# One load buffer fewer and one low-part buffer more in a three-pass graph kernel; the second normalisation group measured earlier

## The chip, the core and the metric

The kernel runs on one core of a Trainium2 chip. The metric is the device time of the program in microseconds (us); lower is better. Five engines work in parallel, each in the order of its own program and joined by semaphores: TensorE (PE, matrix products, with its weight loads shown as PEld), VectorE (DVE), ScalarE (ACT), GpSimd (POOL) and SyncE (SP), whose queue issues nearly all DMA transfers. On-chip data is held in 128 partitions.

## The reference

The input is `x` (4096 x 128) and a square matrix `adj` (4096 x 4096), both float32. What is computed, cut to what matters:

```python
t_eff  = clip(t[0], 1e-8, None)
x_spec = einsum('nk,nc->kc', adj, x)                       # pass 0
coefs  = exp(-evals * t_eff)[:, None]
y      = einsum('nk,kc->nc', adj, coefs * x_spec)          # pass 1
x1     = layernorm(x + y)
d      = rowsum(adj) ** -0.5                               # 0 where infinite
h      = (d[:, None] * adj * d[None, :]) @ x1              # pass 2
out    = layernorm(x1 + (h @ W.T + b))
```

## The kernel before, in words

The matrix is read three times (passes 0, 1 and 2), each time as 64 units of 1 MB (128 partitions x 2048 elements). A unit u runs from 0 to 191; passes 1 and 2 begin with units 64 and 128. Each pass ends with 8 PSUM banks of 128 x 512 that hold its result, one for each group of 512 nodes.

Float32 products are made from two parts. For every unit, ACT copies the loaded data into a rounded high part (`split_high`), DVE subtracts it from the data to give the low part (`split_low`), and TensorE makes twelve matmuls: low part of the stationary operand by high, high by high, high by low. The stationary operand is split in the same way (`stat_high_part` on ACT, `stat_low_part` on DVE; group G = 8 * pass + g).

The buffers form rings, which are what the change resizes:

- `raw` (RAWS = 7) holds what is loaded. SP issues the load of unit u once DVE has made the low part of unit u - RAWS.
- `high` (HIGHS = 6): ACT may write unit u's high part once TensorE has finished unit u - 6.
- `low` (LOWS = 5): DVE may write unit u's low part once TensorE has finished unit u - LOWS.

DVE's program is written by hand, with the extra work placed at fixed units. At the end of pass 1 a loop over k = 0 to 7 makes the low part of unit 120 + LOWS + k (in the code `PASS + LAST + LOWS + k`) and then handles bank k of pass 1's result: for k < 2 it adds the residual from PSUM (`add_residual`), for the others it transposes 32 x 32 blocks out of PSUM (`turn_blocks`). In between stand the moments of a group's layer norm (`row_stats`: four `bn_stats`, four `bn_aggr`, one add), its scale factors (`scales`, which wait for POOL's reciprocal root) and, at k = 4, `stat_low_part(16)`, the low part of the first stationary operand of pass 2. TensorE's first matmul of unit 128 waits for that one, in `bank_products`: `if k == 0: pe.wait_ge(stat_ready, G + 1)`.

ACT's program has the counterpart: it evacuates banks 0 and 1, and after the high part of unit 128 comes `scale(0)`, which waits for `scales(0)` of DVE, writes the scaled node rows, and splits their high part; only then comes the high part of unit 129. In pass 2 ACT's `scale(1)` stands behind the high part of unit 134 and `scale(2)` behind that of unit 143, followed by `normalise(2)` and the high part of unit 144.

The transposed blocks (6 banks of each pass) change partitions through 16 small DMA transfers of 96 KB, in two sets of 8 (`move_blocks`). SP's program puts the sets at fixed distances from the pass's start counted with RAWS:

```python
if u - 2 * PASS - RAWS in (5, 6):
    move_blocks(1, ...)      # waits until all 6 banks are transposed
load(u)
```

At the end, `layer(k)` closes bank k of pass 2 (scale, add, moments), with one of the last low parts ahead of each.

Of the kernel before, what the change touches and what calls it, by code (L numbers as in the profile page):

```python
# [5 lines left out]
def spectral_gcn_kernel(  # L6
# [36 lines left out]
    BANKS = 8  # L43
    BANK = N // BANKS
    GROUP = BANK // P
    GROUPS = TILES // GROUP
# [3 lines left out]
    PASS = TILES * HALVES  # L50
    UNITS = 3 * PASS
    LAST = PASS - BANKS
    RAWS = 7
    HIGHS = 6
    LOWS = 5
    STATS = 2
    EVACS = 3
    NORMS = 2 * GROUPS
# [31 lines left out]
    def loaded_count(u, p):  # L90

        return 16 * sum(loads(v) > p for v in range(u % RAWS, u + 1, RAWS))

# [5 lines left out]
    with ctx:  # L99
# [5 lines left out]

        raw = [sb(f"raw{s}", [P, UNIT]) for s in range(RAWS)]
        high = [sb(f"high{s}", [P, UNIT], fp32r) for s in range(HIGHS)]
# [42 lines left out]
        stat_ready = sem("stat_ready")  # L150
# [7 lines left out]
        bank_read = sem("bank_read")  # L158
# [6 lines left out]
        var_ready = sem("var_ready")  # L165
# [31 lines left out]
        def spectrum(g):  # L197

            if g == 1:
                return evac[TURNED].rearrange("p (m c) -> p m c", m=GROUP)  # L200
            return scaled[:, :, :]
# [378 lines left out]
        def _(dve):  # L580
# [41 lines left out]
            def by_block(rows):  # L622
                return rows.rearrange("p m (q r) -> p q m r", q=QUADS)

            def read_spectrum(k):
                if k < TURNED:
                    dve.wait_ge(turned, k + 1)
                    dve.tensor_tensor(spectrum(k), group_tiles(psum[k][:, :]), per_tile(coefs, k), ALU.mult)\
                        .then_inc(bank_read, 1)
                else:  # L630
                    dve.wait_ge(blocks_moved, 16 * MOVES)
                    dve.tensor_tensor(by_block(spectrum(k)), moved[:, :, k - TURNED],  # L632
                                      coefs[:, tiles_of(k)].unsqueeze(1).unsqueeze(3)
                                      .broadcast_to([P, QUADS, GROUP, BLOCK]), ALU.mult).then_inc(bank_read, 1)
# [21 lines left out]
            def scales(c):  # L656
                dve.wait_ge(rstd_ready, c + 1)
                last = dve.scalar_tensor_tensor(out=shift[:, c, :], in0=moments[:, c, :, 0], scalar=-1.0,  # L658
                                                in1=rstd[:, c, :], op0=ALU.mult, op1=ALU.mult)
                if c < GROUPS:  # L660
                    dve.tensor_tensor(d_rstd[:, c, :], rstd[:, c, :], d_inv[:, tiles_of(c)], ALU.mult)
                    step_done(last)
                    last = dve.tensor_tensor(d_shift[:, c, :], shift[:, c, :], d_inv[:, tiles_of(c)], ALU.mult)  # L663
                last.then_inc(scales_ready, 1)
# [107 lines left out]
            for k in range(BANKS):  # L772
                u = PASS + LAST + LOWS + k
                split_low(u)
                if k < TURNED:
                    add_residual(k)
                else:
                    turn_blocks(1, k)
                if k == 0:
                    dve.wait_ge(bank_read, BANKS + 1)  # L780
                    row_stats(0).then_inc(var_ready, 1)
                if k == 1:
                    scales(0)
                if k == 4:
                    stat_low_part(2 * GROUPS)
                if k == 6:
                    dve.wait_ge(bank_read, BANKS + 2)
                    row_stats(1).then_inc(var_ready, 1)
            dve.wait_ge(small_loaded, 16)
            for u in range(2 * PASS + LOWS, ends[0] + LOWS + 1):  # L790
                split_low(u)
                h = (u - 2 * PASS) // BANKS
                g = h + 1
                if u == 2 * PASS + 2 * BANKS:
                    stat_low_part(2 * GROUPS + 2)
                if u % BANKS == (2 if g == 2 else 0) and 1 < g < GROUPS - 1:
                    add_residual(g)
                if u % BANKS == (3 if g == 2 else 1) and 1 < g < GROUPS - 1:
                    dve.wait_ge(bank_read, BANKS + g + 1)
                    row_stats(g).then_inc(var_ready, 1)  # L800
                if u == 2 * PASS + LAST - BANKS - 1:
                    add_residual(GROUPS - 1)
                if u == 2 * PASS + LAST - BANKS:
                    dve.wait_ge(bank_read, 2 * BANKS)
                    row_stats(GROUPS - 1).then_inc(var_ready, 1)
                if u % BANKS == (5 if g < 3 else 4) and g < GROUPS - 1:
                    scales(g)
                if u == 2 * PASS + LAST - BANKS + 3:
                    scales(GROUPS - 1)
                if u % BANKS == (6 if g < 3 else 5) and g < GROUPS:  # L810
                    add_bias(h)
                if u % BANKS == 7 and g != 2 and g < GROUPS - 1:
                    stat_low_part(2 * GROUPS + g)
                if u == 2 * PASS + LAST - 3:
                    stat_low_part(3 * GROUPS - 1)
# [73 lines left out]
```

## Time and profile before

| what | us |
|---|---|
| median of 3 runs | 553.04 (552.28 to 553.08) |
| the profiled execution | 549.3 |
| its span, first to last instruction | 547.5 |
| TensorE busy | 535.6 (98%), 2396 matmuls |
| VectorE busy | 508.7 (93%), 550 instructions |
| ScalarE busy | 438.9 (80%) |
| DMA | 209.26 MB, mean 382 GB/s |

A unit of twelve matmuls takes TensorE 2.72 us; DVE's subtraction of a whole unit takes 2.29 us (2.20 from one start to the next where they follow each other), ACT's copy 1.92 us (1.80). Busy shares are averages over stages that have different limits, so the rows below are taken by stage.

### The profile page before, as it was taken

How to read it: one execution, taken by the hardware profiler on the slowest of the kernel's cores; microseconds unless marked ns; L12 is line 12 of the kernel's file. 1: busy time of each engine (PE TensorE's matmuls, PEld its weight loads, DVE VectorE, ACT ScalarE, POOL GpSimd, SP SyncE). 2: the span in 40 equal slices, each digit the busy share in tenths (PEclk: the TensorE clock that was granted, in tenths of full speed). 3: DMA queues.
4: the chain of work that ended last, by engine and by line, in shares of the span. 5: the costliest groups of instructions: out<-in, count | busy, mean ns of one | idle time of the engine just before them, and what ended most of it. 6: DMA issues, size and time to landing. Idle time of an engine off the chain costs nothing.

```text
span 547.5 us, 6668 instructions
## 1 busy us (share of the span) xinstructions
PE 535.6 (98%) x2396; PEld 442.7 (81%) x2396; DVE 508.7 (93%) x550; ACT 438.9 (80%) x536; POOL 50.7 (9%) x26
## 2 busy tenths in 40 slices
PE   6999999999999999999999999999999999999995
PEld 4788888888888888888888888888888888888884
DVE  5999988898899887999999998998999999999997
ACT  6999988778776856877777777959889798889664
POOL 0000000000000000220000000220220220220353
PEclk9999999999999999999999999999999999999999
DMA  8999999999999999999999999999999999999312
GB/s 335 417 421 419 418 420 419 418 420 422 418 420 421 402 249 418 420 422 421 422 420 422 421 422 421 421 365 294 420 419 422 417 414 393 384 388 411 157 61 94
DMA packets 32961, 209.26 MB, mean 382 GB/s; under 512 B 4000, under 2 KB 4896, under 8 KB 8736
## 3 DMA queue, kind: packets, MB, share of 16 engines
q1 hardware_dynamic: 32208, 207.59, 94.2%
q10 hardware_dynamic: 720, 1.25, 0.6%
q8 instruction: 19, 0.31, 0.2%
q14 instruction: 14, 0.11, 0.1%
HBM read 203.57 MB, written 2.10 MB: 376 GB/s over the span
## 4 chain that ended last, share of the span: by engine, by line
PE 92%; DVE 5%; DMA 1%; issue 1%; ACT 1%; POOL 0%; POOLq 0%; DVEq 0%; ACTq 0%
PE bank L476 20%; PE bank L467 20%; PE bank L470 20%; PE bank L425 11%; PE bank L434 10%; PE bank L430 10%; DVE low L594 2%; DVE nodes L675 1%; DVE stats L649 1%; DMA nodes<-in_x_dram 1%; DVE moments L652 0%; POOL rstd L571 0%; PE bank L526 0%; ACT high L284 0%; PE bank L449 0%
## 5 line engine op out<-in xcount | busy, mean ns | idle before, releaser
L594 DVE TENSOR_TENSOR low<-raw,high 128x2048 fp32r<-128x2048 f32 (+1 forms) x264 | 441.0, 1707 | 27.6 <-ACT high L280 14.1
L284 ACT ACTIVATE high<-raw 128x2048 fp32r<-128x2048 f32 x128 | 240.9, 1910 | 41.6 <-DMA raw<-in_adj_t_dram 32.9
L280 ACT ACTIVATE high<-raw 128x512 fp32r<-128x512 f32 (+1 forms) x136 | 136.2, 1003 | 23.6 <-DMA raw<-in_adj_dram 23.4
L476 PE MATMUL bank<-low,stat_high 128*128 128x512 f32 x508 | 136.9, 391 | 0.0
L467 PE MATMUL bank<-high,stat_low 128*128 128x512 f32 x508 | 135.9, 389 | 0.0
L470 PE MATMUL bank<-high,stat_high 128*128 128x512 f32 x508 | 135.8, 389 | 0.0
L467 PEld LDWEIGHTS bank<-high,stat_low 128*128 128x128 f32 x508 | 95.3, 188 | 20.0
L470 PEld LDWEIGHTS bank<-high,stat_high 128*128 128x128 f32 x508 | 95.3, 188 | 19.9
L476 PEld LDWEIGHTS bank<-low,stat_high 128*128 128x128 f32 x508 | 94.6, 188 | 19.5 <-DVE low L594 0.4
L425 PE MATMUL bank<-high,stat_high 128*128 128x512 f32 x248 | 79.0, 393 | 5.6 <-ACT high L280 5.6
L434 PE MATMUL bank<-low,stat_high 128*128 128x512 f32 x248 | 78.9, 393 | 0.0
L430 PE MATMUL bank<-high,stat_low 128*128 128x512 f32 x248 | 78.8, 392 | 0.0
L571 POOL TENSOR_TENSOR rstd<-var_eps,minus_half 128x4 f32<-128x4 f32 x15 | 40.9, 2725 | 263.6 <-DVE var_eps L654 263.6
L425 PEld LDWEIGHTS bank<-high,stat_high 128*128 128x128 f32 x248 | 47.0, 190 | 15.7 <-issue 5.3
L434 PEld LDWEIGHTS bank<-low,stat_high 128*128 128x128 f32 x248 | 46.9, 189 | 11.1 <-DVE low L594 1.2
L430 PEld LDWEIGHTS bank<-high,stat_low 128*128 128x128 f32 x248 | 47.0, 189 | 9.6
L338 ACT ACTIVATE nodes<-nodes,shift,rstd 128x128 f32<-128x128 f32 x62 | 25.5, 481 | 5.4 <-DVE shift L658 4.5
L568 POOL TENSOR_TENSOR row_pow<-row_safe,minus_half 128x32 f32<-128x32 f32 x1 | 7.4, 7422 | 227.5 <-DVE row_safe L766 227.5
L328 ACT ACTIVATE scaled<-nodes,d_shift,d_rstd 128x128 f32<-128x128 f32 x32 | 13.2, 483 | 16.1 <-DVE d_shift L663 16.1
L280 ACT ACTIVATION_READ_ACCUMULATOR high<-raw 128x1 f32 x136 | 25.2, 185 | 0.0
L313 ACT ACTIVATE evac<-bank 128x512 f32<-128x512 f32 x11 | 6.5, 594 | 9.4 <-PE bank L476 6.9
L301 ACT ACTIVATE stat_high<-scaled 128x512 fp32r<-128x512 f32 x15 | 9.5, 634 | 5.2 <-DVE scaled L632 3.5
(68 smaller groups left out, 135.8 us busy)
## 6 DMA issues: line engine op xcount, KB each, us to landing
raw<-in_adj_t_dram SPq DMA_DIRECT2D x128, 1024.0 KB, 11.7
raw<-in_adj_dram SPq DMA_DIRECT2D x61, 1024.0 KB, 14.1
moved<-blocks SPq DMA_DIRECT2D x32, 96.0 KB, 5.4
nodes<-in_x_dram SPq DMA_DIRECT2D x7, 256.0 KB, 14.4
out_dram<-nodes SPq DMA_DIRECT2D x7, 256.0 KB, 2.0
raw<-in_adj_dram SPq DMA_DIRECT2D x3, 512.0 KB, 8.1
raw<-in_adj_dram SPq DMA_DIRECT2D x2, 256.0 KB, 3.7
raw<-in_adj_dram ACTq DMA_DIRECT2D x2, 256.0 KB, 5.4
```

Source lines behind the costliest of these rows:

```text
L280: act.activation(high[u % HIGHS][:, cols], raw[u % RAWS][:, cols], ACT.Copy, accum_out=row_parts[:, tile:tile + 1, h * HALF_BANKS + p])\
L284: act.activation(high[u % HIGHS][:, cols], raw[u % RAWS][:, cols], ACT.Copy)\
L328: last = act.activation(scaled[:, m, :], nodes[:, g * GROUP + m, :], ACT.Identity, bias=d_shift[:, g, m:m + 1], scale=d_rstd[:, g, m:m + 1])
L338: last = act.activation(rows, rows, ACT.Identity, bias=shift[:, c, m:m + 1], scale=rstd[:, c, m:m + 1])
L425: pe.matmul(psum[h * HALF_BANKS + q][:, :], s_high, a_high[:, cols], start=(tile == 0), stop=False)
L430: pe.matmul(psum[h * HALF_BANKS + q][:, :], s_low, a_high[:, cols], start=False, stop=False)
L434: mm = pe.matmul(psum[h * HALF_BANKS + q][:, :], s_high, a_low[:, cols], start=False, stop=False)
L467: pe.matmul(psum[k][:, :], s_low[:, m, :], a_high[:, cols], start=(g == 0 and m == 0), stop=False)
L470: pe.matmul(psum[k][:, :], s_high[:, m, :], a_high[:, cols], start=False, stop=False)
L476: mm = pe.matmul(psum[k][:, :], s_high[:, m, :], a_low[:, cols], start=False, stop=(g == GROUPS - 1 and m == GROUP - 1))
L571: pool.tensor_tensor(rstd[:, c, :], var_eps[:, c, :], minus_half[:, 0:GROUP], ALU.pow)\
L594: dve.tensor_tensor(low[u % LOWS][:, cols], raw[u % RAWS][:, cols], high[u % HIGHS][:, cols].bitcast(fp32), ALU.subtract).then_inc(low_rea ...
```

## The change

Three edits. RAWS goes from 7 to 6 and LOWS from 5 to 6, so that a buffer of 8 KB per partition moves from one ring to the other. `row_stats(1)` goes from k = 6 to k = 3 in the loop at the end of pass 1, and `scales(1)` from behind unit 133's low part to k = 6. `read_spectrum` in pass 1 gets one more wait.

```diff
-    RAWS = 7
+    RAWS = 6
     HIGHS = 6
-    LOWS = 5
+    LOWS = 6
...
                     dve.wait_ge(blocks_moved, 16 * MOVES)
+                    dve.wait_ge(stat_ready, GROUPS + k)
...
                 if k == 1:
                     scales(0)
+                if k == 3:
+                    dve.wait_ge(bank_read, BANKS + 2)
+                    row_stats(1).then_inc(var_ready, 1)
                 if k == 4:
                     stat_low_part(2 * GROUPS)
                 if k == 6:
-                    dve.wait_ge(bank_read, BANKS + 2)
-                    row_stats(1).then_inc(var_ready, 1)
+                    scales(1)
...
-                if u % BANKS == (5 if g < 3 else 4) and g < GROUPS - 1:
+                if u % BANKS == (5 if g == 2 else 4) and 1 < g < GROUPS - 1:
                     scales(g)
```

Since every place in DVE's loop is counted from LOWS, and every place of the small transfers from RAWS, the new sizes also move instructions. On DVE, at the start of the loop at the end of pass 1 (the first row is the low part of unit 125), before:

```order
L594 TENSOR_TENSOR low0<-raw6,high5 128x2048
L640 TENSOR_TENSOR nodes<-bank0,nodes 128x512
L649 BN_STATS stats<-nodes 128x6 x4
L652 BN_AGGR moments<-stats 128x2 x4
L654 TENSOR_SCALAR var_eps<-moments 128x4
L594 TENSOR_TENSOR low1<-raw0,high0 128x2048
```

and after:

```order
L594 TENSOR_TENSOR low5<-raw5,high5 128x2048
L594 TENSOR_TENSOR low0<-raw0,high0 128x2048
L641 TENSOR_TENSOR nodes<-bank0,nodes 128x512
L650 BN_STATS stats<-nodes 128x6 x4
L653 BN_AGGR moments<-stats 128x2 x4
L655 TENSOR_SCALAR var_eps<-moments 128x4
```

The low part of unit 126 now stands ahead of bank 0's residual instead of behind its moments, and so does every later low part with respect to the step of its k.

Further on in the same loop, on DVE, from k = 2. Before, the rows begin with the low part of unit 127:

```order
L594 TENSOR_TENSOR low2<-raw1,high1 128x2048
L619 STREAM_TRANSPOSE blocks<-bank2 128x4x128
L594 TENSOR_TENSOR low3<-raw2,high2 128x2048
L619 STREAM_TRANSPOSE blocks<-bank3 128x4x128
L594 TENSOR_TENSOR low4<-raw3,high3 128x2048
L619 STREAM_TRANSPOSE blocks<-bank4 128x4x128
L601 TENSOR_TENSOR stat_low0<-scaled,stat_high0 128x512
L594 TENSOR_TENSOR low0<-raw4,high4 128x2048
```

and after, with the low part of unit 128:

```order
L594 TENSOR_TENSOR low2<-raw2,high2 128x2048
L619 STREAM_TRANSPOSE blocks<-bank2 128x4x128
L594 TENSOR_TENSOR low3<-raw3,high3 128x2048
L619 STREAM_TRANSPOSE blocks<-bank3 128x4x128
L650 BN_STATS stats<-nodes 128x6 x4
L653 BN_AGGR moments<-stats 128x2 x4
L655 TENSOR_SCALAR var_eps<-moments 128x4
L594 TENSOR_TENSOR low4<-raw4,high4 128x2048
L619 STREAM_TRANSPOSE blocks<-bank4 128x4x128
L601 TENSOR_TENSOR stat_low0<-scaled,stat_high0 128x512
```

The subtraction that TensorE's unit 128 waits for (`stat_low0<-scaled`) has group 1's moments and one more low part (that of unit 130) ahead of it.

On SP, at the start of pass 1 (64 loads of pass 1 begin with the row of 9 or 8), the difference is

```order
-L228 DMA raw<-in_adj_t_dram 128x2048 x9
+L228 DMA raw<-in_adj_t_dram 128x2048 x8
 L236 DMA moved<-blocks 32x768 x8
 L228 DMA raw<-in_adj_t_dram 128x2048
```

Both sets of small transfers now stand one load earlier in SP's program. The same holds at the start of pass 2, where 66 loads separate them from these: the first set stands ahead of the load of unit 139, where that load stood ahead of it.

## Rows read from the trace of the kernel before

**Rows 1.** Stretch, length; busy us (count) of PE, PEld, DVE, ACT, POOL; PEclk, DMA, GB/s.

```profile
30.00:170.00 140.00, 140.00 (x619) 115.94 (x618) 129.26 (x110) 119.62 (x210) 0.00 (x0) 1.00 1.01 419
...
205.00:330.00 125.00, 125.00 (x552) 103.20 (x551) 117.61 (x68) 96.94 (x55) 7.42 (x1) 1.00 1.01 421
```

**Rows 2.** The same view, and below it DVE's waits from 400 to 545 us.

```profile
397.10:538.30 141.20, 141.20 (x656) 117.70 (x655) 140.21 (x212) 116.48 (x119) 30.76 (x11) 1.00 0.83 337
```

```profile
DVE shift L658 <- POOL rstd L571: 0.3, 2, 0.2
```

**Rows 3.** Timeline at the end, TensorE and DVE: start, us, engine, line, operation.

```profile
535.12 1.05 PE L526 MATMUL bank<-small_sb,evac 128*128 128x128 f32 x8
```

```profile
537.26 1.12 DVE L675 SCALAR_TENSOR_TENSOR nodes<-bank,d_inv,nodes 128x128 f32<-128x128 f32 x4
```

**Rows 4.** Timeline at the start of pass 1: SP, ACT, weight loads.

```profile
197.98 5.61 SPq L228 DMA_DIRECT2D raw<-in_adj_t_dram  x6
```

```profile
208.34 1.92 ACT L284 ACTIVATE high<-raw 128x2048 fp32r<-128x2048 f32 x1 [3.60 <-DMA raw<-in_adj_t_dram]
```

```profile
212.63 0.53 PEld L476 LDWEIGHTS bank<-low,stat_high 128*128 128x128 f32 x3 [0.41 <-DVE low L594]
```

**Rows 5.** DVE's timeline at the end of pass 1.

```profile
341.29 0.68 DVE L640 TENSOR_TENSOR nodes<-bank,nodes 128x512 f32<-128x512 f32 x1
...
346.88 2.29 DVE L594 TENSOR_TENSOR low<-raw,high 128x2048 fp32r<-128x2048 f32 x1
...
352.53 2.25 DVE L594 TENSOR_TENSOR low<-raw,high 128x2048 fp32r<-128x2048 f32 x1
...
355.33 0.65 DVE L601 TENSOR_TENSOR stat_low<-scaled,stat_high 128x512 fp32r<-128x512 f32 x1
355.89 2.28 DVE L594 TENSOR_TENSOR low<-raw,high 128x2048 fp32r<-128x2048 f32 x1
...
358.73 2.25 DVE L594 TENSOR_TENSOR low<-raw,high 128x2048 fp32r<-128x2048 f32 x1
...
361.53 0.83 DVE L649 BATCH_NORM_STATS2 stats<-nodes 128x6 f32<-128x128 f32 x4
...
362.89 2.29 DVE L594 TENSOR_TENSOR low<-raw,high 128x2048 fp32r<-128x2048 f32 x1
365.10 0.71 DVE L619 STREAM_TRANSPOSE blocks<-bank 128x512 f32<-128x512 f32 x1
```

**Rows 6.** ACT's timeline there, and TensorE's first matmuls of unit 128.

```profile
339.48 1.91 ACT L284 ACTIVATE high<-raw 128x2048 fp32r<-128x2048 f32 x1
...
347.27 1.63 ACT L328 ACTIVATE scaled<-nodes,d_shift,d_rstd 128x128 f32<-128x128 f32 x4
...
349.47 3.71 ACT L284 ACTIVATE high<-raw 128x2048 fp32r<-128x2048 f32 x2
```

```profile
358.80 1.07 PE L467 MATMUL bank<-high,stat_low 128*128 128x512 f32 x4
```

**Rows 7.** Timeline of SP, ACT and DVE at the start of pass 2.

```profile
361.00 4.53 SPq L228 DMA_DIRECT2D raw<-in_adj_t_dram  x2
365.83 5.77 SPq L236 DMA_DIRECT2D moved<-blocks  x8
```

```profile
388.93 1.92 ACT L284 ACTIVATE high<-raw 128x2048 fp32r<-128x2048 f32 x1 [0.56 <-DMA raw<-in_adj_t_dram]
391.39 1.65 ACT L328 ACTIVATE scaled<-nodes,d_shift,d_rstd 128x128 f32<-128x128 f32 x4 [0.54 <-DVE d_shift L663]
...
395.16 5.51 ACT L284 ACTIVATE high<-raw 128x2048 fp32r<-128x2048 f32 x3
```

```profile
397.09 2.29 DVE L594 TENSOR_TENSOR low<-raw,high 128x2048 fp32r<-128x2048 f32 x1 [0.72 <-ACT high L284]
```

**Rows 8.** Busy time by stretch at the start and at the end of the span.

```profile
5.00:9.00 4.00, 3.65 (x9) 2.82 (x10) 2.05 (x4) 2.34 (x9) 0.00 (x0) 1.00 1.02 402
```

```profile
541.00:547.50 6.50, 0.71 (x4) 0.52 (x4) 3.45 (x18) 2.53 (x6) 1.62 (x3) 0.81 0.34 121
```

## The prediction

> **What bounds the kernel now.** I read the busy times by stretch first, then what DVE waits for, then the timelines of the two places where a pass begins. TensorE is busy for all of each long stretch, from 30 to 170 us and from 205 to 330 [rows 1], and from 397 to 538 [rows 2]: to there its twelve matmuls per unit set the pace. The reader should not stop at that. In passes 0 and 1 the DMA share is 1.01 as well [rows 1]: the transfers run without a pause, a little faster than TensorE (1.049 MB at 421 GB/s is 2.49 us for a unit against 2.72), and feed a lead that grows slowly. And from 397 us to the end DVE has no idle time either: busy 140.2 of 141.2 us, the only waits behind 400 us and before the last rows being 0.3 us for POOL [rows 2]. At the end it is DVE that is late: TensorE has delivered bank 6 at 535.12 + 1.05 = 536.2, and DVE comes to it at 537.26 [rows 3]. So **the end is set by DVE, 1.1 us behind TensorE**, and the time follows from the moment at which DVE's unbroken run begins. That is the low part of unit 144 at 397.09, which waited for ACT [rows 7]. Whatever moves this start moves the end one for one; only if it comes over 1.1 us earlier does TensorE take over.
>
> **Passes 0 and 1, one load buffer fewer.** The load of a unit is issued one low part (about 2.5 us) later. It costs nothing as long as the queue doesn't run dry. The six remaining buffers less the two that ACT and DVE are working on leave four transfers queued, some 10 us of work. I take 0, with a transfer of 2.5 us as the other end.
>
> At the start of pass 1 SP has other work as well. Before, six loads follow the second set of small transfers, the first (unit 74) at 197.98 [rows 4]; now unit 73 is issued there, and 74 behind it. But the queue holds the same bytes up to and with unit 74 in both orders, and if it never pauses 74 lands when it did: ACT had waited 3.6 us for it until 208.34, and TensorE lost 0.41 us to its low part at 212.63 [rows 4]. Unit 73 then lands one load's 2.49 us before 74, at 205.9; 1.9 for ACT and 2.3 for DVE make 210.1, and TensorE wants it one unit (2.72) before 212.2, at 209.5. That is 0.6 us late, in place of the 0.4 of now and not on top of it. I take 0, and up to 2.5 for a queue that did pause.
>
> The added wait for `stat_ready` is for something DVE itself did six low parts earlier: 0. What is queued behind it is DVE's whole program, so its bound is a few tenths for six waits.
>
> **The sixth low buffer.** It can only help where DVE waits for TensorE. There the high part, which keeps its six buffers, is next: it ends 1.9 us after TensorE frees a buffer, so most of a unit's lead (2.7 us) is not to be had, 0.8 us at best, and DVE then stands before unit 126, whose high part ends at 339.48 + 1.91 = 341.39 [rows 6] because ACT must evacuate bank 0 first. So DVE begins its loop at 341.4 with a low part still to make, where before it began at 341.29 without one [rows 5].
>
> **The chain at the start of pass 2**, step by step.
> - Low part of unit 126: 2.2 us, to 343.6. Then what before filled 341.29 to 346.88 [rows 5], 5.6 us, with one low part, two residuals, one set of moments, POOL's root and `scales(0)`: to 349.2. It was 346.9: **+2.3**.
> - ACT's `scale(0)` waits for that. It began at 347.27, now 349.2, and unit 129's high part follows 2.2 us later: start 349.47 before [rows 6], 351.4 now, ready at 353.3.
> - DVE makes low part 128 and the transposition (2.8 us, as 352.53 to 355.33 [rows 5]) by 352.0, then waits 1.3 us for that high part. Low part 129 and transposition from 353.3: 2.8, to 356.1. Group 1's moments: 361.53 to 362.89 [rows 5] is 1.4, to 357.5. Low part 130 and transposition: 355.89 to 358.73 is 2.8, to 360.3. `stat_low_part(16)`: 0.65, done at 361.0. Before, it was done at 355.98.
> - TensorE wanted it at 358.80 [rows 6]. The slack of 2.8 us is used up, and **TensorE stands for 2.2 us**. Of the 5.0 us by which it is late, 2.2 are the extra low part, 1.4 the moments and 1.3 the wait behind `scale(0)`.
> - DVE goes on at 360.9: low part and transposition twice (358.73 to 361.53 is 2.8), 366.5; `scales(1)`, a new place, 0.3 (no wait for the root: the moments lie 9 us back); low part 133, 2.2; the last transposition, 0.7: **369.7, before 365.10 + 0.71 = 365.8** [rows 5].
>
> **What is queued behind it.** SP issues the small transfers once that last transposition is done. Before, the second of two loads (unit 139) went out at about 365.2, then the first set at 365.83 [rows 7]. Now the set comes first, at 369.7, and load 139 behind it. From then the queue works without a pause until unit 143, on the same bytes (two sets, five loads) in both orders, but it begins 369.7 - 365.2 = **4.5 us** later. Unit 143 landed at 388.93, when ACT's wait for it ended [rows 7]; now 393.4. ACT's copy takes 1.8 from start to start, and `scale(2)` stood 0.54 us for DVE [rows 7], which has nothing to do meanwhile, so this wait is absorbed: scale at 395.2. From there to unit 144's high part is 395.16 - 391.39 = 3.8 [rows 7]: 399.0, before 395.16. So low part 144 begins **3.8 us later**, at 400.9.
>
> **The sum.** DVE's 141 us of unbroken work follow, with the same instructions and no idle time that could give any of it back. TensorE is 2.2 us later, less than 3.8, so it is not what DVE waits for; and DVE's lead at unit 144's low part shrinks by 1.6, not to zero (it was ready at 399.4, and wanted 16 units and eight matmuls behind 358.80, at 404.1). The end is 3.8 us later: 549.3 becomes 553.1 in the profiled execution. The median of the runs lies 3.7 us above that execution's own time, so I put the sum on it in proportion: 553.04 x 553.1 / 549.3 = **556.9 us**. The earlier moments were to spare ACT its wait before `scale(1)`; that wait does shrink, but what ends last there is the DMA queue.
>
> **The rivals.**
> 1. *Nothing queues.* The lead at the end of pass 1 absorbs the new order, as it would if ACT's and DVE's steps were shorter than these rows say by 2 us, and DVE keeps what the sixth buffer and the earlier moments spare it, such as the 0.72 us at 397.09 [rows 7]. Then DVE is early, and TensorE's 1.1 us [rows 3] is the most that can be won, about half in fact since the last half bank ends with TensorE: 552.5. Against it: the slack was 2.8 us, and one low part and one set of moments alone are 3.6. Chance 0.12, half of it below -0.2%.
> 2. *Only TensorE's stall counts.* If the small transfers aren't what holds unit 143, DVE makes up its delay in the idle time before 397 us, and the end moves by TensorE's 2.2 us less the up to 1.1 that DVE had lagged: 554.1 to 555.2. It decides if unit 143 lands before 391. Chance 0.13.
> 3. *The load queue runs dry with six buffers* at the start of pass 1: up to 2.5 us on TensorE there, which shifts everything behind it: 557.5 to 559.4. For it: the 3.6 us wait for a load [rows 4]. Chance 0.12.
> 4. *The clock falls in the stall.* At the start, nine matmuls took 3.65 us, 0.43 each, against 0.227 later; the granted clock's mean in the last 6.5 us is 0.81, below 2.4 GHz, with TensorE idle for most of it [rows 8]. A stall of 2.2 us that ended with nine such matmuls would cost TensorE another 1.8 us; 4.0 in all against DVE's 3.8, so the end moves to about 557.3. The Trainium skill ("TensorE: Matmul & The Clock Gate", HAM oscillation) holds that a long idle gap puts the engine back to half rate; the last stretch's row agrees. The stalls in the body of this trace (the largest 0.41 us) are too short to show it. Chance 0.05.
> 5. *The edits cancel out*: a delay at unit 128 of about the 1.1 us by which DVE trails, made up before 397 us. 553.0, chance 0.05.
>
> My forecast has 0.53. For the range I keep rivals 2 to 4: **554.2 to 559.2**. A measurement of this kernel tells about 0.2% (1.1 us) from no change, so: faster 0.06, same 0.11, slower 0.83.
>
> **What would show it.** TensorE idle for about 2 us at unit 128, put down to DVE `stat_low`; that instruction ending near 361; a wait of DVE for ACT's high part near 353; the first set of small transfers of pass 2 issued near 369.7; ACT's waits for loads up to 393; the low part of unit 144 at about 401 with hardly a wait behind it; no more lost at 212 us than 0.4. I am wrong if TensorE passes unit 128 without a stall, or if DVE is idle between 401 and 540.

## The result and the profile after

| what | before | after |
|---|---|---|
| median of 8 runs each, taken together, us | 550.44 (548.90 to 553.08) | 555.37 (553.97 to 556.32) |
| the profiled execution, us | 549.3 | 556.3 |
| its span, us | 547.5 | 554.1 |
| mean granted clock of TensorE | 0.998 | 0.996 |

The ratio after to before is 1.0087, with a 95% interval of 1.0062 to 1.0111: the change costs 0.9%, about 4.8 us. The forecast was 556.9 us beside a before of 553.04, a ratio of 1.0070. The two profiled executions lie further apart (7.0 us) than the medians (4.9): the traced execution of after is the slowest of its eight, and every difference of two traces below is to be read with that. The base matters as much: the three runs from which the forecast's 553.04 came are the slowest three of the eight of before. In the four later series of the kernel before (11 to 29 runs each) the medians are 549.2 to 549.9 us, with 13 of 91 runs above 551.5; beside those, 555.37 us would be 5.5 to 6.2 us more, a ratio of 1.010 to 1.011.

The start of pass 1, answering to [rows 4]: SP's loads, ACT and the weight loads that waited.

```profile
198.06 17.28 SPq L228 DMA_DIRECT2D raw<-in_adj_t_dram  x9
198.92 1.92 ACT L284 ACTIVATE high<-raw 128x2048 fp32r<-128x2048 f32 x1 [3.68 <-DMA raw<-in_adj_t_dram]
205.75 1.92 ACT L284 ACTIVATE high<-raw 128x2048 fp32r<-128x2048 f32 x1 [4.91 <-DMA raw<-in_adj_t_dram]
208.24 1.92 ACT L284 ACTIVATE high<-raw 128x2048 fp32r<-128x2048 f32 x1 [0.58 <-DMA raw<-in_adj_t_dram]
210.04 0.77 PEld L476 LDWEIGHTS bank<-low,stat_high 128*128 128x128 f32 x4 [0.49 <-DVE low L594]
```

Unit 73 arrives at 205.75 and unit 74 at 208.24, where before 74 arrived at 208.34. The one wait of TensorE is 0.5 us for unit 73 instead of 0.4 for unit 74. Nothing is lost here.

The end of pass 1, answering to [rows 5]: DVE's timeline.

```profile
341.66 2.29 DVE L594 TENSOR_TENSOR low<-raw,high 128x2048 fp32r<-128x2048 f32 x1 [0.91 <-ACT high L284]
...
349.18 0.17 DVE L659 SCALAR_TENSOR_TENSOR shift<-moments,rstd 128x4 f32<-128x4 f32 x1 [0.30 <-POOL rstd L571]
...
353.73 2.29 DVE L594 TENSOR_TENSOR low<-raw,high 128x2048 fp32r<-128x2048 f32 x1 [1.35 <-ACT high L284]
...
356.57 0.83 DVE L650 BATCH_NORM_STATS2 stats<-nodes 128x6 f32<-128x128 f32 x4
...
360.78 0.65 DVE L601 TENSOR_TENSOR stat_low<-scaled,stat_high 128x512 fp32r<-128x512 f32 x1
...
369.42 0.71 DVE L619 STREAM_TRANSPOSE blocks<-bank 128x512 f32<-128x512 f32 x1
```

The chain runs as it was added up: loop begun at 341.7 (forecast 341.4), scale factors of group 0 at 349.2 (349.2), a wait of 1.35 for ACT's high part (1.3), `stat_low` done at 361.4 (361.0), the last transposition done at 370.1 (369.7).

ACT and TensorE there, answering to [rows 6], and below them two stretches by busy time, the first of them with the granted clock (PEclk) of the matmuls behind the stall.

```profile
349.58 1.65 ACT L328 ACTIVATE scaled<-nodes,d_shift,d_rstd 128x128 f32<-128x128 f32 x4 [2.04 <-DVE d_shift L664]
```

```profile
361.48 1.93 PE L467 MATMUL bank<-high,stat_low 128*128 128x512 f32 x4 [2.34 <-DVE stat_low L601]
363.21 1.91 PE L470 MATMUL bank<-high,stat_high 128*128 128x512 f32 x4
364.91 1.18 PE L476 MATMUL bank<-low,stat_high 128*128 128x512 f32 x4
```

```profile
361.40:366.00 4.60, 4.52 (x13) 3.57 (x14) 4.60 (x4) 1.05 (x1) 0.00 (x0) 0.63 0.79 285
...
370.00:376.00 6.00, 6.00 (x28) 4.95 (x27) 6.00 (x6) 6.00 (x8) 0.00 (x0) 1.00 0.51 136
```

TensorE waits 2.3 us for `stat_low`, as forecast (2.2). But then four matmuls take 1.93 us where four took 1.07 [rows 6]: nine of them run 0.43 us apart, at the lower of the two clock levels, and the mean of the stretch is 0.63. Rival 4 had put 0.05 on that. The second row is for the next step: from 370 to 376 us the DMA engines are busy for 0.51 of the time.

The start of pass 2, answering to [rows 7]: SP, ACT, DVE.

```profile
370.16 6.06 SPq L236 DMA_DIRECT2D moved<-blocks  x8
376.26 0.58 SPq L228 DMA_DIRECT2D raw<-in_adj_t_dram  x1
376.94 5.20 SPq L236 DMA_DIRECT2D moved<-blocks  x8
```

```profile
388.08 1.92 ACT L284 ACTIVATE high<-raw 128x2048 fp32r<-128x2048 f32 x1 [3.71 <-DMA raw<-in_adj_t_dram]
...
396.00 1.92 ACT L284 ACTIVATE high<-raw 128x2048 fp32r<-128x2048 f32 x1 [1.03 <-DMA raw<-in_adj_t_dram]
397.83 1.64 ACT L328 ACTIVATE scaled<-nodes,d_shift,d_rstd 128x128 f32<-128x128 f32 x4
...
401.58 3.70 ACT L284 ACTIVATE high<-raw 128x2048 fp32r<-128x2048 f32 x2
```

```profile
385.77 0.69 DVE L644 TENSOR_TENSOR nodes<-moved,nodes 128x512 f32<-128x512 f32 x1 [3.46 <-DMA moved<-blocks]
...
403.51 2.29 DVE L594 TENSOR_TENSOR low<-raw,high 128x2048 fp32r<-128x2048 f32 x1 [3.26 <-ACT high L284]
```

The first set goes out at 370.2, in its place. Unit 143's load, though, is there at 396.0 and not at 393.4; from it to the start of unit 144's high part it is 5.6 us, as forecast. So low part 144 begins at 403.5, **6.4 us later than before and not 3.8**.

From there to the end, answering to [rows 2]: busy time by stretch, and DVE's waits from 404 to 546 us.

```profile
403.50:544.90 141.40, 139.49 (x645) 115.53 (x644) 140.26 (x212) 117.20 (x119) 28.80 (x11) 1.00 0.84 338
```

```profile
DVE shift L659 <- POOL rstd L571: 0.3, 2, 0.2
```

And at the end, answering to [rows 3]: TensorE, DVE, and DVE's last instruction.

```profile
541.99 1.16 PE L526 MATMUL bank<-small_sb,evac 128*128 128x128 f32 x8 [0.28 <-ACT evac L313]
```

```profile
543.83 1.12 DVE L676 SCALAR_TENSOR_TENSOR nodes<-bank,d_inv,nodes 128x128 f32<-128x128 f32 x4
...
551.40 0.43 DVE L852 TENSOR_TENSOR nodes<-nodes,rstd 128x256 f32<-128x256 f32 x1 [0.46 <-POOL rstd L576]
```

DVE works for 140.3 of 141.4 us again, and bank 6's closing step comes 543.83 - 537.26 = 6.6 us later. TensorE has idle time now (139.5 busy), because it waits for DVE's results. The chain that ended last says the same: TensorE holds 52% of it and DVE 24%, since from 403.5 us on it lies on DVE, but for one piece through TensorE and ACT from 505 to 515 us. (In the kernel before TensorE holds 92%.)

```profile
PE 52%; DVE 24%; DMA 8%; issue 8%; ACT 3%; SPq 3%; POOL 1%; POOLq 0%; DVEq 0%; ACTq 0%
```

### The profile page after: what moved, and what is told of

Its sections match the earlier page's. It is cut to its first block, busy times and chain, and to the rows that moved or that the text cites. A ratio compares the mean times of both kernels' runs of the same rounds, so it can differ in the third digit from the quotient of the medians.

```text
span 554.1 us, 6673 instructions
## 1 busy us (share of the span) xinstructions
PE 538.2 (97%) x2396; PEld 444.1 (80%) x2396; DVE 508.9 (92%) x550; ACT 439.3 (79%) x536; POOL 48.8 (9%) x26
## 4 chain that ended last, share of the span: by engine, by line
PE 52%; DVE 24%; DMA 8%; issue 8%; ACT 3%; SPq 3%; POOL 1%; POOLq 0%; DVEq 0%; ACTq 0%
DVE low L594 16%; PE bank L425 9%; PE bank L434 9%; PE bank L430 9%; PE bank L476 9%; PE bank L467 8%; PE bank L470 8%; DMA raw<-in_adj_dram 4%; DMA raw<-in_adj_t_dram 4%; DVE stats L650 2%; ACT high L284 2%; SPq L236 2%; POOL rstd L571 1%; DVE moments L653 1%; DVE nodes L676 1%
## 5 line engine op out<-in xcount | busy, mean ns | idle before, releaser
L571 POOL TENSOR_TENSOR rstd<-var_eps,minus_half 128x4 f32<-128x4 f32 x15 | 38.9, 2596 | 272.2 <-DVE var_eps L655 272.2
```

The source lines that it names most:

```text
L571: pool.tensor_tensor(rstd[:, c, :], var_eps[:, c, :], minus_half[:, 0:GROUP], ALU.pow)\
```

## The experiments

Two theories were held against each other. **Theory C** is the prediction's: the end follows the start of low part 144, which follows the last transposition, the small transfers and the loads behind them. **Theory S** is rival 2's: the end follows TensorE's stall at unit 128. The table has, from one trace each, TensorE's wait for `stat_low` at unit 128, the start of low part 144, the start of DVE's last instruction, and what lies between those two; the ratio to the kernel before is from the timed runs, with its 95% interval. The traces differ by up to 1 us in when pass 1 ends (kernel 3's by 2.3), so single starts compare to about that; the second table takes this out.

| kernel | wait at 128 | low part 144 | last | between | ratio |
|---|---|---|---|---|---|
| before | 0 | 397.09 | 544.81 | 147.7 | 1 |
| after | 2.3 | 403.51 | 551.40 | 147.9 | 1.0087 (1.0062 to 1.0111) |
| 1: after, `stat_low` at k = 3 | 0 | 401.46 | 549.32 | 147.9 | 1.0071 (1.0044 to 1.0098) |
| 2: after, moments back at k = 6 | 0.9 | 400.93 | 548.80 | 147.9 | 1.0061 (1.0039 to 1.0084) |
| 3: after, DVE's old order | 0 | 401.73 | 549.46 | 147.7 | 1.0027 (1.0004 to 1.0050) |
| 4: before, `stat_low` late | 2.7 | 397.42 | 546.98 | 149.6 | 1.0053 (1.0033 to 1.0072) |
| 5: before, last transposition late | 0 | 400.56 | 548.34 | 147.8 | 1.0044 (1.0030 to 1.0059) |
| 6: after, transfers one load later | 2.4 | 400.05 | 547.92 | 147.9 | 1.0058 (1.0036 to 1.0080) |
| 7: before, moments early | 0 | 396.12 | 543.90 | 147.8 | 1.0007 (0.9981 to 1.0032) |
| 8: before, six load buffers | 0 | 397.79 | 545.55 | 147.8 | 1.0021 (1.0005 to 1.0037) |
| 9: the two buffers exchanged, all else as before | 0 | 400.38 | 548.11 | 147.7 | 1.0028 (1.0009 to 1.0046) |
| 10: before, `normalise(2)` late | 0 | 396.8 | 544.53 | 147.7 | 0.9974 (0.9955 to 0.9993) |
| 11: after once more | 2.35 | 403.00 | 550.85 | 147.9 | one execution |
| 12: after, `normalise(2)` late | 2.3 | 400.96 | 549.09 | 148.1 | 1.0084 (1.0067 to 1.0102) |

The column to read first is "between": 147.7 to 148.1 us in all but kernel 4. Wherever low part 144 begins, the end comes that much later, with a stall at unit 128 or without. The step ahead of it is as steady: low part 144 begins 7.5 us after unit 143's arrival in the changed kernel (both executions) and in kernels 1, 2, 3, 5, 6, 8 and 9. It is 8.2 us in the kernel before, 6.7 in kernel 10 and 6.0 in kernel 12.

The second table sets the traces beside the timed runs. The first row is how much later than in the kernel before low part 144 begins, less what the trace is later (or sooner) already at TensorE's first matmul of unit 127 (356.07 us before). The second is the kernel's median less that of the kernel before in the same series.

| us | after | 1 | 2 | 3 | 4 | 5 | 6 | 7 | 8 | 9 | 10 | 12 |
|---|---|---|---|---|---|---|---|---|---|---|---|---|
| low part 144 later by | 6.2 (kernel 11: 5.6) | 5.2 | 4.2 | 2.3 | 0.3 | 2.9 | 2.7 | -0.5 | 1.7 | 3.0 | -0.3 | 4.3 |
| median later by | 4.9 | 4.9 | 4.3 | 2.3 | 3.7 | 2.7 | 3.0 | -0.4 | 0.8 | 2.1 | -0.7 | 4.5 |

But for kernel 4, whose end is set by TensorE, and the changed kernel, whose own series had the slow runs of before in it, the two rows agree within 1 us.

**1. The stall taken away.**

```diff
                 if k == 3:
+                    stat_low_part(2 * GROUPS)
                     dve.wait_ge(bank_read, BANKS + 2)
                     row_stats(1).then_inc(var_ready, 1)
-                if k == 4:
-                    stat_low_part(2 * GROUPS)
```

> The changed kernel with one edit: the low part of the first stationary operand of pass 2 (stat_low_part(16)) goes to the front of step k = 3, ahead of group 1's moments and of unit 130's low part. It then ends near 356.5 us, before TensorE wants it at about 359. Both theories: no stall at unit 128, granted clock 1.00 there. They differ in the end. Theory S (TensorE's stall and its half-rate stretch set the end): 4.4 us come back and the time is within 1 us of the kernel before. Theory C (the end is set by DVE's unbroken run from unit 144's low part, held by the late last transposition, the small transfers and the load of unit 143): the last transposition still ends at 370, unit 144's low part starts at 402 to 403.5, and the time stays 4 to 5 us above before.

TensorE passes unit 128 without waiting, and the time stays at 1.0071, inside the interval of the changed kernel. Theory S had the time within 1 us of the kernel before; it is 4.9 us above by the medians. Low part 144 began at 401.46, which is 402.3 with pass 1's earlier end taken out, and 402 to 403.5 was expected. TensorE gets its wait back later, at unit 144:

```profile
404.42 1.21 PE L467 MATMUL bank<-high,stat_low 128*128 128x512 f32 x4 [2.74 <-DVE stat_low L601]
```

**2. The moments put back.**

```diff
-                if k == 3:
-                    dve.wait_ge(bank_read, BANKS + 2)
-                    row_stats(1).then_inc(var_ready, 1)
                 if k == 4:
                     stat_low_part(2 * GROUPS)
                 if k == 6:
-                    scales(1)
+                    dve.wait_ge(bank_read, BANKS + 2)
+                    row_stats(1).then_inc(var_ready, 1)
...
+                if u == 2 * PASS + LOWS:
+                    scales(1)
```

> The changed kernel with group 1's moments back at k = 6 and its scale factors behind unit 134's low part, as before; the buffers as in the change. stat_low_part(16) then ends 1.4 us sooner, near 360. Both: a stall of 0.9 to 1.2 us in place of 2.5, with little or no stretch at half rate behind it. The moments stand ahead of the last transposition in either place, so that one still ends near 370. Theory S: 1.5 to 3.5 us come back. Theory C: at most 0.5 us comes back, the time stays 4 us or more above before.

The stall shrinks by the 1.4 us that the moments take, to 0.9, and the ratio by less than its interval. The rest of the stall is the extra low part and the wait for ACT's high part, which is 1.35 us here too, less the slack of 2.8. One expectation missed: at most 0.5 us was to come back, but low part 144 begins 1.4 to 2.0 us sooner than in the changed kernel's two executions, with pass 1's end taken out. Of that, 0.3 us is `scales(1)`, which no longer stands ahead of the last transposition, and 0.7 to 1.1 us is the first set, which SyncE issued in 4.96 us and not in 5.70 or 6.06. The moments stand ahead of the last transposition in both placings, and so cost it nothing.

**3. DVE's program placed as before, with the new buffers.**

```diff
+    LEAD = 5
...
-                u = PASS + LAST + LOWS + k
+                u = PASS + LAST + LEAD + k
```

(The other places on DVE that count from LOWS likewise, and the moments back at k = 6.)

> Six load and six low buffers as in the change, but DVE's program in the order of the kernel before (its places counted from 5, moments at k = 6). stat_low_part(16) ends at 356, the last transposition at 366. Only the load of unit 139 now stands behind the first set of small transfers. Theory S: no stall, so the time of before within 0.5 us. Theory C: unit 143 lands about 2 us later than the 388.9 of before, unit 144's low part starts near 399, and the time is 1.5 to 2.5 us above before.

This gives most of the loss back, 1.0027 for 1.0087, and leaves a part. Its trace is slower than most of its runs: TensorE stood once at the start of pass 1, and everything behind it is some 2.3 us later.

```profile
209.88 1.20 PE L468 MATMUL bank<-high,stat_low 128*128 128x512 f32 x4 [1.77 <-ACT high L285]
```

So rival 3 (the load queue runs dry with six buffers) exists in one execution of this kernel; the changed kernel's two traces lost 0.5 and 0.6 us there.

**4. The stall alone, in the kernel before.**

```diff
-                if k == 4:
-                    stat_low_part(2 * GROUPS)
                 if k == 6:
+                    stat_low_part(2 * GROUPS)
                     dve.wait_ge(bank_read, BANKS + 2)
```

> The kernel before with one edit: stat_low_part(16) goes from k = 4 to the front of k = 6, so it ends near 361.5 and TensorE stalls by about 2.6 us at unit 128, as in the change, while the last transposition (366) and the small transfers stay where they are. It measures the stall by itself. Both: TensorE 4.2 to 4.5 us later behind unit 128, of which 1.8 at half rate. If DVE's chain is untouched (theory C), unit 144's low part starts within 1.5 us of 397.1 and TensorE becomes what ends last: the time is 3 to 4 us above before, since DVE had trailed by 1.1. Theory S gives 4.4 us or more above, the stall carried through whole.

Low part 144 begins where it did, TensorE stands for 2.7 us, without the half rate behind it that was expected, and the time rises by 0.53% (2.9 us; 2.2 us in the trace, 544.81 to 546.98). So the stall is not harmless: with DVE on time it sets the end. Rival 2's sum, the stall less up to 1.1, gives 1.6 to 2.7 us here; the trace has 2.2, the timed runs 2.9 with an interval from 1.8 to 4.0. In the changed kernel DVE is 6.4 us late, more than the stall, and the later of the two counts, not their sum.

**5. The late transposition alone, in the kernel before.** The transposition of bank 7 goes behind unit 134's low part.

```diff
-                else:
+                elif k < BANKS - 1:
                     turn_blocks(1, k)
...
                 split_low(u)
+                if u == 2 * PASS + LOWS + 1:
+                    turn_blocks(1, BANKS - 1)
```

> The kernel before with one thing moved: the transposition of bank 7 at the end of pass 1 stands behind unit 134's low part instead of unit 132's, so it ends near 370.3 us instead of 365.8, and the small transfers with it; nothing at unit 128 changes. Theory C (the end follows the start of unit 144's low part, and that follows the small transfers and the loads behind them): no stall of TensorE at unit 128; first set issued at 370.3, low part 144 at 401 to 403.5 instead of 397.1, the end 3.8 to 6.4 us later than before, ratio 1.007 to 1.012. Theory S (the end follows TensorE's stall at unit 128): no stall, DVE makes the delay up in its idle time, ratio 1.000 to 1.002.

No stall, and 1.0044: theory C's direction, but less of it. In the trace low part 144 and the end come 3.5 us later (2.9 with pass 1's end taken out), under the 3.8 expected, and the ratio is below the 1.007 it gave. One link of the chain, with nothing else changed, makes the kernel slower: the last transposition is 4.7 us late, and that is worth about 3 us in the trace and 2.4 us (1.6 to 3.2) in the timed runs. The queue works at half here as well. Load 139 does stand ahead of the set in this kernel, but it went out by 366.1, and by 371.05 the queue has run low:

```profile
355.34 10.73 SPq L228 DMA_DIRECT2D raw<-in_adj_t_dram  x4
371.05 4.95 SPq L236 DMA_DIRECT2D moved<-blocks  x8
```

```profile
371.05:377.05 6.00, 6.00 (x28) 4.95 (x28) 4.76 (x4) 6.00 (x7) 0.00 (x0) 1.00 0.54 130
```

**6. The small transfers one load later, in the changed kernel.**

```diff
-                if u - 2 * PASS - RAWS in (5, 6):
+                if u - 2 * PASS - RAWS in (6, 7):
```

> The changed kernel with both sets of small transfers of pass 2 one load later in SP's program (ahead of loads 140 and 141, as in the kernel before, instead of 139 and 140). Low part 133, which frees load 139, ends 0.7 us before the last transposition, so load 139 goes out ahead of the first set and gives the queue work during it. Theory C: low part 144 starts 1 to 2.5 us sooner than the 403.5 of the changed kernel, and the end with it: ratio to the kernel before 1.004 to 1.007. Theory S: the stall of TensorE at unit 128 (2.5 us) is as it was, so is the time: ratio 1.009.

The transposition ends where it did and the first set goes out at 370.26, as in after, but load 139 is ahead of it. Here the same stretch as above, of this kernel:

```profile
370.00:376.00 6.00, 6.00 (x28) 4.98 (x27) 6.00 (x6) 6.00 (x7) 0.00 (x0) 1.00 0.99 300
```

and of the changed kernel's second execution (kernel 11):

```profile
370.00:376.00 6.00, 6.00 (x29) 4.95 (x28) 6.00 (x6) 6.00 (x7) 0.00 (x0) 1.00 0.54 146
```

The DMA share is 0.99 instead of 0.51 or 0.54. Of 6 us, that is 2.9 us of idle queue in the changed kernel, and unit 143 arrives at 392.54 instead of 396.00 (395.50 in kernel 11), 3.0 to 3.5 us sooner:

```profile
392.54 1.92 ACT L284 ACTIVATE high<-raw 128x2048 fp32r<-128x2048 f32 x1 [0.56 <-DMA raw<-in_adj_t_dram]
```

Low part 144 moves with it, by more than the 1 to 2.5 us expected, while TensorE's stall is as long as it was. The ratio falls by 0.3%, and the two intervals overlap, so the gain rests on the trace. This is the piece that the prediction had missed.

**7. The third edit alone.** The moments at k = 3 and `scales(1)` at k = 6, in the kernel before.

> The kernel before with the third edit alone: group 1's moments at k = 3 and its scale factors at k = 6. stat_low_part(16) then ends 1.4 us later, at 357.4, still before TensorE wants it at 358.80, and the last transposition ends where it did, since the moments stood ahead of it before as well. Both theories: no stall, low part 144 at 397.1, ratio 0.998 to 1.002. If it is slower than that, the moments cost by themselves in a way that neither names.

Nothing, as both theories said: 1.0007.

**8. The first edit alone.**

```diff
-    RAWS = 7
+    RAWS = 6
```

> The kernel before with the first edit alone: six load buffers instead of seven. The last transposition stays at 365.8 us, but the small transfers now stand ahead of load 139 and not of load 140. Theory C: the first set goes out at 365.8 with nothing ahead of it, load 139 behind it; low part 144 starts about 2 us later (the changed kernel in the old order had +2.3 beside its later start), the end 1.5 to 2.3 us later: ratio 1.002 to 1.005, more if the start of pass 1 slips as well. Theory S: no stall at unit 128, ratio 1.000 to 1.002.

1.0021, as theory C had it, though the interval (1.0005 to 1.0037) leaves room for theory S's 1.000 to 1.002; the trace decides. The last transposition isn't late here. What has changed is the order of load 139 and the first set, and that each load is issued one low part later:

```profile
364.22 0.33 SPq L228 DMA_DIRECT2D raw<-in_adj_t_dram  x1
364.84 5.02 SPq L236 DMA_DIRECT2D moved<-blocks  x8
369.91 1.21 SPq L228 DMA_DIRECT2D raw<-in_adj_t_dram  x1
...
390.28 1.92 ACT L284 ACTIVATE high<-raw 128x2048 fp32r<-128x2048 f32 x1 [0.56 <-DMA raw<-in_adj_t_dram]
```

In this execution pass 1 ended 1.0 us sooner than in before's, so unit 143 at 390.28 stands for 391.3, against 388.93 [rows 7]: 2.3 us later, about the time of one load. The half-idle set is not what costs here: load 138, issued at 364.22, is still in the queue when the set goes out. The second row has the six microseconds from there on, with a share of 0.92. The idle time stands ahead of the set, in the first row: 0.11 of 11.04 us are 1.2 us, where the same stretch of the kernel before has a share of 0.99.

```profile
353.80:364.84 11.04, 11.04 (x51) 9.13 (x50) 10.97 (x18) 7.38 (x4) 2.77 (x1) 1.00 0.89 347
364.84:370.84 6.00, 6.00 (x28) 4.99 (x27) 5.23 (x6) 3.51 (x6) 0.21 (x1) 1.00 0.92 275
```

**9. The exchange of the buffers and nothing else.** As kernel 3, with both passes' small transfers put back to where they stood:

```diff
-                if u - PASS - RAWS in (2, 3):
+                if u - PASS - RAWS in (3, 4):
...
-                if u - 2 * PASS - RAWS in (5, 6):
+                if u - 2 * PASS - RAWS in (6, 7):
```

> The exchange of the two buffers and nothing else: six load and six low-part buffers, with DVE's order, the moments and the places of the small transfers (ahead of loads 140 and 141) all as in the kernel before. Load 139 now needs the low part of unit 133, which ends 2.4 us behind the last transposition (368.2 against 365.8), so both it and the sets behind it go out that much later. Theory C: low part 144 starts 1.7 to 2.4 us later than before, the end 1.2 to 2.4 us later, ratio 1.002 to 1.005, like the six load buffers alone. Rival: it was only the changed places of instructions that cost time, and six load buffers do as well once these are put back: ratio 0.998 to 1.002.

1.0028: the places alone are not the cause. With six load buffers load 139 must wait for low part 133, and either it stands behind the sets (kernels 3 and 8) or the sets wait with it (this one, first set at 368.71 instead of 365.83 [rows 7]). Low part 144 begins 3.3 us later, more than the 1.7 to 2.4 expected. The three come out alike, 1.0021 to 1.0028.

**10. A version meant to beat both.** The kernel before with ACT's `normalise(2)` behind unit 144's high part.

```diff
-                if g < GROUPS - 1 and u % BANKS == 7:
+                if g < GROUPS - 1 and u % BANKS == 7 and g != 2:
                     normalise(g).then_inc(normed, 1)
+                if u == 2 * PASS + 2 * BANKS:
+                    normalise(2).then_inc(normed, 1)
```

> A version meant to be faster than both: the kernel before with ACT's normalise(2) behind the high part of unit 144 instead of ahead of it, which brings that high part 1.6 us forward. Theory C: DVE's wait of 0.72 us ahead of low part 144 goes, the end comes at most 0.7 us sooner (TensorE is 1.1 us ahead of DVE there, so it does not hold it): ratio 0.9985 to 1.000, and 0.9987 by the profile's own end. Theory S: nothing changes, 1.000.

0.9974 (0.9955 to 0.9993), faster than the kernel before. DVE's wait of 0.72 us ahead of low part 144 [rows 7] is gone: the low parts of units 143 and 144 now follow each other.

```profile
394.18 1.91 ACT L284 ACTIVATE high<-raw 128x2048 fp32r<-128x2048 f32 x1
394.62 4.49 DVE L596 TENSOR_TENSOR low<-raw,high 128x2048 fp32r<-128x2048 f32 x2
```

From unit 143's arrival to low part 144 it is 6.7 us instead of 8.2, but in this execution unit 143 itself came 1.2 us later (390.15), so the trace's own end came only 0.3 us sooner (544.53). The interval of the timed runs reaches from 0.07% to 0.45%; that all of the 0.26% comes from this wait is not shown.

**11. The changed kernel once more.**

> The changed kernel once more, for two things in its profiled execution that may not be there every time: the nine matmuls at half rate behind the stall at unit 128, and the 6.06 us that SyncE took for the first set of small transfers of pass 2 (5.0 us in two experiments built on it). If both are chance: 5.0 us for the set, low part 144 near 402.4 instead of 403.5, and matmuls 0.227 us apart from the second after the stall on. If they belong to the kernel: both again.

The stall comes again, the half rate doesn't:

```profile
361.58 1.19 PE L467 MATMUL bank<-high,stat_low 128*128 128x512 f32 x4 [2.35 <-DVE stat_low L601]
362.61 1.08 PE L470 MATMUL bank<-high,stat_high 128*128 128x512 f32 x4
```

Low part 144 begins at 403.00 all the same, 0.5 us sooner than in the first trace. So the slow matmuls do not belong to the kernel, and what brought them once is not known; SyncE's time for the set was 5.70 us, between the two values expected, and the cause of its spread stays open.

**12. `normalise(2)` late in the changed kernel** (the diff of kernel 10).

> The changed kernel with ACT's normalise(2) behind the high part of unit 144 instead of ahead of it. Theory C: that high part comes 1.6 us forward and low part 144, which waits 2.9 to 3.3 us for it, starts near 401.4 instead of 403.0; the end comes 1.6 us sooner than the changed kernel's, ratio to the kernel before 1.005 to 1.007; TensorE still stalls 2.5 us at unit 128. Theory S: the stall is as it was and so is the time, ratio 1.009.

The trace is clear, the timed runs are not. From unit 143's arrival to low part 144 it is 5.96 us and not 7.5, theory C's 1.6 sooner; the end is 1.8 to 2.3 us sooner than in the changed kernel's two traces, 0.6 of it from an earlier pass 1. The timed runs give 1.0084 (1.0067 to 1.0102), above the 1.005 to 1.007 expected and no gain beside the changed kernel's 1.0087. But the two ratios have different bases: the medians themselves are 553.69 and 555.37 us, those of the kernel before in the two series 549.23 and 550.44.

## Why the prediction was right, and where its size was off

- **Direction and time.** Slower, by 1.0087 where 1.0070 was forecast; the measured 555.37 us lies in the range of 554.2 to 559.2. The rivals with no change or a gain are out. That the time came so close is partly luck: the base of 553.04 was 2.6 us above the 550.44 of all eight runs, and the delay put on it, 3.8 us, was too short, so the two errors worked against each other. On 550.44 the same delay gives 554.3. By its absolute time rival 2 (554.1 to 555.2) lies nearer to 555.37 than the forecast's 556.9; it is the experiments that part the two.
- **Passes 0 and 1 at nothing.** Held in both traces of the changed kernel (0.5 and 0.6 us, in place of 0.4). Kernel 3's 1.8 us shows that the bound of 2.5 us had been no mere form.
- **The chain to `stat_low` and the stall.** Every step came within 0.5 us, the last transposition 0.4 us later than added up. The split of `stat_low`'s delay was right too: without the moments (kernel 2) 0.9 us of the stall stays.
- **The step that failed in size** is this one: "From then the queue works without a pause until unit 143, on the same bytes (two sets, five loads) in both orders, but it begins ... 4.5 us later". The bytes are the same, but the queue does pause, and the late start is worth less than 4.5 us. SyncE issues the eight transfers of the first set over 6.06 us, and with nothing queued ahead of them they leave the DMA engines half idle: a share of 0.51 from 370 to 376 us, 2.9 us lost. In the kernel before load 139 was in the queue and filled that time: its share from 366 to 372 us is 0.95 (the first row below). Ahead of the set the changed kernel's engines lose 2.7 us, 0.18 of the 15.02 us of the fourth row; the second row has the same stretch of the kernel before, with 0.1 lost. That is what the late start costs, since for the rest of it the queue still carries loads. Over the whole stretch up to unit 143's arrival (the third and the last row) the engines are idle 5.4 us longer than before and busy 1.3 us longer. Unit 143 came 7.1 us later (396.00 against 388.93), not 4.5, and low part 144 6.4, not 3.8. Why the same bytes keep the engines busy 1.3 us longer is not known. Kernel 6 takes the pause away and gets 3.0 to 3.5 us of it back. Kernel 8 does not have it, and kernel 5 has it as part of its delay.

```profile
366.00:372.00 6.00, 6.00 (x28) 4.95 (x28) 5.06 (x6) 3.69 (x6) 0.04 (x1) 1.00 0.95 270
354.80:365.83 11.03, 11.03 (x51) 9.12 (x50) 10.96 (x18) 7.36 (x4) 2.77 (x1) 1.00 0.99 400
354.80:388.93 34.13, 34.13 (x152) 28.26 (x151) 32.16 (x41) 25.85 (x21) 5.15 (x2) 1.00 0.99 348
...
355.14:370.16 15.02, 12.68 (x49) 10.00 (x48) 14.95 (x24) 11.25 (x14) 2.99 (x1) 0.89 0.82 297
355.14:396.00 40.86, 38.52 (x163) 31.39 (x162) 37.05 (x47) 27.84 (x26) 6.02 (x2) 0.96 0.86 295
```

- **From the start of low part 144 to the end, one for one.** Shown in thirteen traces: 147.7 to 148.1 us, whatever came before. The exception (kernel 4, 149.6) is where TensorE's stall exceeds DVE's delay by more than the 1.1 us that DVE trails.
- **"TensorE is 2.2 us later, less than 3.8, so it is not what DVE waits for."** Held: with the stall gone (kernel 1) the time stays. In one trace the half rate made TensorE 4.4 us late at unit 129 (365.93 against 361.51: 2.7 at the end of the stall, nine times 0.2 behind it), against DVE's 6.4, so rival 4 came about without deciding. Its sum in the prediction was wrong as well: TensorE is 1.1 us ahead of DVE, so 4.0 us on TensorE against 3.8 on DVE would not have moved the end to 557.3; it takes 1.1 us more than DVE's delay.
- **Rival 2** was right of the stall by itself (kernel 4, 0.53%) and wrong of this kernel: low part 144 was late by more. **Rival 3** occurred in one execution of a relative of the kernel.
- **What stays open.** How large the loss is: 4.8 us by the recorded ratio, 5.5 to 6.2 by the later series of the kernel before, 6.6 between the two traces at DVE's last instruction. How much of it each link holds is known to about 1 us only. Nor is it known why SyncE takes 4.96 us for a set in one execution and 6.06 in another.

So the loss divides thus. The sixth low buffer was filled by an extra low part that stood ahead of the residuals, the transpositions and `stat_low`. That low part (2.2 us), the wait for ACT's high part behind it (1.35) and `scales(1)` in its new place (0.3) made the last transposition 4.3 us late. Such a delay by itself (kernel 5, 4.7 us late, its half-idle set included) puts low part 144 2.9 us later and costs 0.44%. The lost load buffer has every load issued one low part later, which puts low part 144 1.7 us later by itself and costs 0.21% (kernel 8; 0.27 and 0.28% in kernels 3 and 9). Together that is 4.6 of the 5.6 to 6.2 us by which low part 144 was late, and 0.65% of the 0.87%; whether the rest is noise or comes of having both at once is not shown. The moments cost nothing here: they add 1.4 us to a stall that doesn't count.

## What to carry to other kernels

Places that are counted from the size of a ring move when the ring is resized: look at what one more step of lead puts ahead of the results that others wait for. When a stall and a late engine stand side by side, take each away by itself; the later one counts, and removing the visible stall (kernel 1) may buy nothing. A queue that "works on the same bytes" is only as fast as its issues: small transfers want a large one ahead of them, and still in the queue, to fill the time in which they are being issued. And a forecast in absolute time is no better than its base: three runs had put it 2.6 us too high.

## What the runs showed of the hardware

- Eight transfers of 96 KB took SyncE 4.95 to 6.06 us to issue. With nothing else in the queue they kept the DMA engines busy for 0.51 to 0.54 of the time at 130 to 146 GB/s (the changed kernel's two executions, kernel 5), with a 1 MB load still in the queue ahead of them for 0.99 at 300 GB/s (kernel 6).
- A wait of 2.3 us of a busy TensorE was followed by nine matmuls at 0.43 us in one execution of the changed kernel, and by none in the other; nor after 2.74 us (kernel 1, unit 144), 2.7 (kernel 4), 2.4 (kernel 6) or 2.3 (kernel 12). That is one in six. The nine ran at the lower of the clock's two levels (1.2 GHz; the mean granted clock of 361.4 to 366 us is 0.63), those behind them at the full rate of 2.4 GHz. The Trainium skill ("TensorE: Matmul & The Clock Gate", HAM oscillation) tells of a kernel that falls back in every wait for data, its waits being about 3 to 5 us; the same page (Part 1) calls the number of slow matmuls at a kernel's start run-variable. Here, with shorter waits and in the middle of a kernel, it varies too: the same wait did it once and not the next time.
